# Attention with a symmetric score matrix: strips 0 and 1 follow 31 and 30 at the change of phases, and first-phase transfers are placed later

### Which function is being tuned?

```python
def reference(x, W, b, weight):          # x (8, 4096, 1024)
    n = layernorm(x)
    f = einsum('bsd,hd->bsh', n, W) + b
    e = einsum('bih,bjh->bij', f, f) + clip(abs(j - i), 0, 10) * 0.01
    x = x + einsum('bij,bjh->bih', softmax(e, axis=-1), f)
    n = layernorm(x)
    scale = maximum(mean(abs(weight)), 1e-5)
    w_ternary = clip(round(weight / scale), -1, 1)
    return x + einsum('bsi,oi->bso', n, w_ternary * scale)
```

### What was edited?

The first pass over the weights moves from chunks 1 and 2 to chunks 2 and 3, the second from chunks 3 to 5 to chunks 4 to 6, and their rooms `fst` from a chunk of fT to rooms of f_sb. 24 of the 28 f transposes are spread over chunks 2 to 6 and four are in chunk 7. The second phase takes strips 31, 30, 0, 1, 29, 2, 28, ...; `eB2`, `p1` and `pTb` take other rooms; strips 0 and 1 are loaded earlier in ScalarE's program; the maxima are copied from PSUM to `mrow` before the wait for the columns; the spread tile has two buffers, and the spread for the fourth strip stands ahead of the first `sub` of the loop; the quantised weights are loaded one strip later.

```diff
-F_DMA = {1: range(0, 1), 2: range(1, 4), 3: range(4, 8), 4: range(8, 13),
-         5: range(13, 20), 6: range(20, 28)}
+F_DMA = {2: range(0, 2), 3: range(2, 5), 4: range(5, 10), 5: range(10, 16),
+         6: range(16, 24)}
 N_FDMA = 28
 F_AT = {c: spread(list(F_DMA[c]), c) for c in F_DMA}
-ABS_AT = {1: spread([0, 1, 2], 1), 2: spread([3, 4, 5, 6, 7], 2)}
-SCALE_AT = score_groups(3)[0]
-Q_AT = {3: spread([0, 1, 2], 3), 4: spread([3, 4, 5], 4), 5: spread([6, 7], 5)}
-ORD = [31, 30]
-for _k in range(15):
-    ORD += [_k, 29 - _k]
+F_AT[7] = {(31, 0): [24], (31, 3): [25], (31, 6): [26], (30, 1): [27]}
+ABS_AT = {2: spread([0, 1, 2], 2), 3: spread([3, 4, 5, 6, 7], 3)}
+SCALE_AT = score_groups(4)[0]
+Q_AT = {4: spread([0, 1, 2], 4), 5: spread([3, 4, 5], 5), 6: spread([6, 7], 6)}
+ORD = [31, 30, 0]
+for _k in range(14):
+    ORD += [_k + 1, 29 - _k]
+ORD += [15]
...
-        fst = [at(chunk_room(6) + i * 4 * KiB, D, F32, f"fst{i}")
+        fst = [at(R_F + (24 + 2 * i) * 2 * KiB, D, F32, f"fst{i}")
...
-              at(chunk_room(4), S, F32, "eB2")]
+              at(chunk_room(2), S, F32, "eB2")]
...
-                at(chunk_room(3), S, BF16, "p1")]
+                at(chunk_room(4), S, BF16, "p1")]
...
-              at(chunk_room(2), S, BF16, "pTb")]
+              at(chunk_room(5), S, BF16, "pTb")]
...
+        spr = [misc(P, F32, f"spr{i}") for i in range(2)]
+        mrow = misc(P, F32, "mrow")
...
             def spread_negm(t):
-                if t > 1:
-                    eng.wait_ge(p_mr, t - 1)
-                eng.tensor_scalar(tmp[:, :], idf[:, :], 0.0, negm[:, I:I + 1],
-                                  ALU.mult, ALU.add).then_inc(v_tmp, 1)
+                if t > 2:
+                    eng.wait_ge(p_mr, t - 2)
+                eng.tensor_scalar(spr[t % 2][:, :], idf[:, :], 0.0,
+                                  negm[:, I:I + 1], ALU.mult,
+                                  ALU.add).then_inc(v_tmp, 1)
             def sub(t):
+                eng.wait_ge(p_mr, t)
+                eng.tensor_copy(mrow[:, :], MB[:, 0:P]).then_inc(v_mc, 1)
+                eng.wait_ge(v_mc, t)
                 eng.wait_ge(d_col[t % 3], col_no(t))
-                eng.wait_ge(p_mr, t)
-                mbv = MB[:, 0:P].unsqueeze(1).broadcast_to([P, n, P])
+                mbv = mrow[:, :].unsqueeze(1).broadcast_to([P, n, P])
                 eng.tensor_tensor(dst, dst, mbv, ALU.add).then_inc(v_sub, 1)
...
-                if t + 2 < NST:
+                if 1 <= t < NST - 2:
                     sub(t + 2)
...
                 if t + 3 < NST:
                     spread_negm(t + 3)
+                if t == 0:
+                    sub(2)
...
-                if (tiles[0], h) == (24, 0):
-                    eng.wait_ge(v_wq, NH)
...
                 elif t == 2:
-                    eng.wait_ge(p_er, SIDX[(28, 5)] + 1)
+                    eng.wait_ge(p_er, SIDX[(28, 3)] + 1)
+                    upto = SIDX[(28, 0)]
+                elif t == 3:
                     upto = SIDX[(28, 0)]
...
+                        if g == (28, 3):
+                            load(2)
                         if g == (28, 5):
                             exp_row(1)
+                            load(3)
                         if g == (28, 6):
-                            load(2)
                             exp_col(1)
-            load(3)
...
                 else:
-                    eng.wait_ge(v_sub, t - 1)
-                eng.transpose(MB[:, 0:P], tmp[:, :],
+                    eng.wait_ge(v_mc, t - 1)
+                eng.transpose(MB[:, 0:P], spr[t % 2][:, :],
...
             def f_trans(s):
+                if s == 24:
+                    eng.wait_ge(v_wq, NH)
...
             for s in range(4, 12):
                 x_load(s)
-            ft_load(0)
-            ft_load(1)
             for c in range(1, NCH):
...
+                if c == 1:
+                    ft_load(0)
+                    ft_load(1)
...
             res_load(0)
-            for k in range(2):
-                eng.wait_ge(d_qs[k], two_no(NH - 2 + k))
-            for i in newest(N_SC - 1):
-                eng.wait_ge(d_er[SLOT[i]], er_no(i))
-            eng.dma_start(wqT[:, :], wq_d[:, :]).then_inc(d_wq, 16)
             for t in range(NST):
                 if 2 <= t + 1 < NST:
                     ptrans(t + 1)
+                if t == 1:
+                    for k in range(2):
+                        eng.wait_ge(d_qs[k], two_no(NH - 2 + k))
+                    for i in newest(N_SC - 1):
+                        eng.wait_ge(d_er[SLOT[i]], er_no(i))
+                    eng.dma_start(wqT[:, :], wq_d[:, :]).then_inc(d_wq, 16)
```

More of the change, by code:

```diff
@@ L256, in build_nc @@
          v_ng, v_tmp, v_sub, v_l, v_rl, v_o1, v_l2, v_fin, v_tot, v_scale,
-         v_lt, v_wq) = [
+         v_lt, v_wq, v_mc) = [
             sem("v_" + n) for n in (
@@ L260, in build_nc @@
                 "fold", "ng", "tmp", "sub", "l", "rl", "o1", "l2", "fin",
-                "tot", "scale", "lt", "wq")]
+                "tot", "scale", "lt", "wq", "mc")]
         a_ln, a_rs, a_te, a_fT, a_er, a_abs, a_row, a_col = [
@@ L737, in exp_row @@
                 elif t == 1:
-                    eng.wait_ge(p_er, SIDX[(28, 3)] + 1)
+                    eng.wait_ge(p_er, SIDX[(28, 4)] + 1)
                 else:
@@ L749, in exp_col @@
                 if t == 1:
-                    eng.wait_ge(p_er, SIDX[(28, 2)] + 1)
+                    eng.wait_ge(p_er, SIDX[(28, 5)] + 1)
                 else:
@@ L776, in load @@
                     upto = N_SC - 1
-                if t <= 3:
+                if t <= 4:
                     for i in newest(upto):
@@ L1120, in ft_load @@
                     eng.wait_ge(a_abs, n - 1)
+                else:
+                    eng.wait_ge(g_cast, NH)
                 c = n % NH
```

### What does the profiler show before the change?

How to read it: one execution, slowest core, us unless ns; L and a number is a source line. 1 busy time by engine, 2 the same in 40 slices (tenths; PEclk the granted TensorE clock), 3 DMA queues, 4 the chain that set the end, 5 groups by cost and what they waited for, 6 DMA issues and landing times.

```text
span 987.5 us, 14947 instructions; the slowest of 8 cores (982.7 to 987.5 us)
## 1 busy us (share of the span) xinstructions
PE 931.0 (94%) x4570; PEld 451.5 (46%) x4636; DVE 539.0 (55%) x878; ACT 310.4 (31%) x477; POOL 242.7 (25%) x304
## 2 busy tenths in 40 slices
PE   7989889999999997759999999999999999999997
PEld 6744344444444444324444444444444444444443
DVE  5657558878776377045645454453544535354332
ACT  4645434343433444032233032222313213232200
POOL 5111121313132122030332133032223314223210
PEclk9999899999999999869999999999999999999998
DMA  9689879999594279999989999999999998998341
GB/s 283 213 217 240 223 195 259 269 246 265 126 228 156 75 234 208 243 300 220 236 214 241 200 228 242 217 216 247 218 224 220 233 229 201 246 211 191 98 83 65
DMA packets 254398, 208.88 MB, mean 212 GB/s; under 512 B 161776, under 2 KB 225648, under 8 KB 252016
## 3 DMA queue, kind: packets, MB, share of 16 engines
q1 hardware_dynamic: 174976, 106.20, 48.4%
q10 hardware_dynamic: 68592, 67.11, 27.8%
q0 software_dynamic: 10752, 34.61, 11.0%
HBM read 115.35 MB, written 53.48 MB: 171 GB/s over the span
## 4 chain that ended last, share of the span: by engine, by line
PE 84%; DMA 7%; issue 3%; DVE 2%; ACT 2%; SPq 1%; ACTq 0%; DVEq 0%
PE pb L1069 43%; PE pb L936 19%; PE pb L988 11%; PE pb L919 9%; DMA eB<-escr 4%; DMA fst<-ft 3%; DMA xe<-x 1%; SPq L1103 1%; DVE cmax L457 0%; PE pb L897 0%; SPq L1090 0%; PE pb L973 0%; ACT er L720 0%; PE pb L964 0%; DVE st L390 0%
## 5 line engine op out<-in xcount | busy, mean ns | idle before, releaser
L936 PE MATMUL pb<-fT 128*128 128x512 bf16 (+3 forms) x1152 | 233.8, 363 | 1.0 <-ACT fT L702 1.0
L1069 PE MATMUL pb<-f,pTa 128*128 128x512 bf16 x1002 | 229.7, 382 | 2.7 <-DVE tmp L482 1.6
L1069 PE MATMUL pb<-f,pTb 128*128 128x512 bf16 x1003 | 230.0, 382 | 1.1
L936 PEld LDWEIGHTS pb<-fT 128*128 128x128 bf16 x1152 | 110.3, 98 | 117.8 <-issue 3.9
L602 DVE SCALAR_TENSOR_TENSOR o<-pb,st,xres 128x512 f32<-128x512 f32 x64 | 48.0, 751 | 206.3 <-PE pb L1069 204.3
L1069 PEld LDWEIGHTS pb<-f,pTa 128*128 128x128 bf16 x1024 | 100.9, 100 | 120.4 <-issue 4.8
L1069 PEld LDWEIGHTS pb<-f,pTb 128*128 128x128 bf16 x1024 | 101.0, 100 | 119.1 <-issue 3.5
L336 POOL DMA_DIRECT2D escr<-er x144 | 78.8, 548 | 289.3 <-ACT er L720 194.4
L450 DVE TENSOR_REDUCE rm<-er 128x1 f32<-128x512 f32 (+2 forms) x144 | 92.1, 640 | 70.3 <-ACT er L720 65.1
L919 PE MATMUL pb<-ln1T,WT 128*128 128x512 bf16 (+1 forms) x628 | 116.4, 343 | 11.4 <-ACT fT L702 9.4
L720 ACT COPY er<-pb 128x512 f32<-128x512 f32 (+2 forms) x144 | 78.2, 550 | 137.1 <-PE pb L936 108.0
(11 more groups left out here) (80 smaller groups left out, 461.6 us busy)
## 6 DMA issues: line engine op xcount, KB each, us to landing
escr<-er POOLq DMA_DIRECT2D x120, 256.0 KB, 5.7
xres<-x SPq DMA_DIRECT2D x32, 512.0 KB, 7.6
out<-outb SPq DMA_DIRECT2D x32, 512.0 KB, 6.6
xb<-x SPq DMA_DIRECT2D x27, 512.0 KB, 6.1
fst<-ft SPq DMA_DIRECT2D x16, 512.0 KB, 7.7
wst<-wt SPq DMA_DIRECT2D x8, 512.0 KB, 13.2
eB<-escr ACTq DMA_DIRECT2D x2, 1984.0 KB, 22.8
eB<-escr ACTq DMA_DIRECT2D x2, 1920.0 KB, 22.7
```

What stands on the lines that cost most here:

```text
L936: inst = eng.matmul(bk[:, 0:n].rearrange("p (a x) -> p a x", x=P), fT4[:, I, h, :], fT4[:, 4 * cc:4 * cc + n // P, h, :], start=(h == 0), ...
L1069: inst = eng.matmul(bank[2 * (t % 2) + nb][:, :], pT[t % 2][:, j * P:(j + 1) * P], f_sb[:, j * D + nb * 512:j * D + (nb + 1) * 512], start ...
```

### What were the times without the change?

| | |
|---|---|
| median of 3 runs | 991.59 us (987.36 to 992.22) |
| the profiled execution's own time | 989.13 us |
| its span, slowest core | 987.5 us |
| TensorE matmul busy | 931.0 us (94%) |
| VectorE busy | 539.0 us (55%) |
| ScalarE busy | 310.4 us (31%) |
| GpSimd busy | 242.7 us (25%) |
| HBM read and written | 115.35 MB, 53.48 MB |

### Did it help?

Run time went down by 1.7%.

The changed kernel takes 973.96 us (972.41 to 975.88, 4 runs) against 991.69 us of the kernel before beside it: a ratio of 0.9829, 95% interval 0.9810 to 0.9848, or 17.7 us less.

The account below looks back on a forecast made before the run. The prediction took TensorE as fed all the time except at the weight waits in score chunks 1 and 2 and at the change of phases. 991.6 - 10 - 10 gave about 971 us, range 960 to 984 us.

Parts of the forecast that it names:

- The first step: Score chunks 1 and 2: ScalarE's wait for feed-forward weights before emptying PSUM goes; idle time and clock give about 10 us.
- The 12.4 us of idle time: TensorE idle from 60 to 131 us, 4.75 + 7.61 us; most of it was expected back.
- the clock's loss: From 60 to 131 us, granted clock 0.93 costs about 7% of 58.6 us busy, 4 us; half expected back.
- fed everywhere else: Outside the weight waits in chunks 1 and 2 and the change of phases, TensorE is fed all the time.
- The old wait goes: Change of phases: TensorE's little transpose no longer waits 15.6 us for the spread queued behind strip 0's addition on VectorE.
- No new wait in chunk 7: Chunk 7: the four late f transposes put there cause no new wait.
- The term of 10 us for the change of phases: Earlier spread, maxima copied out and strip 0 asked for about 13 us earlier give 10 us of the 15.6 us wait.
- The prediction's warning: Change of phases: DMA full (1.12); strip 1's load, second transpose and quantised weights compete, so not all is gained.
- The maxima's early copy: Change of phases: copying the maxima out, with the spread ahead and strip 0 asked for earlier, removes the 15.6 us wait.
- The strongest way to the other side: Earlier column loads delay two probability strips' transposes and quantised weights some 20 us, weights' stalls move to chunk 3: about 998 us.

### Why was the prediction right in the total and half right in its parts?

Forecast was a time of 971 us, 10 us from the first phase and 10 us from the change of phases. Measured were 973.96 us against 991.69 us. The main cause is the first phase: with its part of the change alone the kernel took 981.77 us, a ratio of 0.9894 (0.9860 to 0.9928), about 10 us less. The part at the change of phases alone took 986.4 us, 0.9935 (0.9909 to 0.9961), about 6 us less. Multiplied, the two give 0.9830; the whole measured 0.9829. The traces say the same: as a mean of the eight cores the last chunk of scores begins 9.2 us earlier, from there to the eighth strip of the second phase it takes 7.4 us less, and the rest takes 452.8 us in both kernels.

- The first step, that ScalarE would no longer wait for weight transfers while TensorE needs it, held. ScalarE empties the banks that TensorE fills. From 60 to 170 us TensorE waited 4.2 to 9.6 us for its copies of f, over the cores of the kernel before; with the transfers asked for later and spread over 28 groups, it waited at most 0.7 us for them, up to 210 us. The DMA engines stayed as busy (0.97 and 0.99 against 0.91 and 0.99): what changed is who waited for them.
- The 10 us for the first step came out right with parts that were not, and that is in part luck. The 12.4 us of idle time held a wait of 2.84 us for the weights' scale, which the change only moves from chunk 3 to chunk 4. On the core of the page 7.1 us of idle time were saved, and all of the clock's loss, about 4 us, came back, not half of it. The forecast also took TensorE to be fed everywhere else; it stood 9.6 us in the first 60 us, which the change leaves alone (chunk 1's scores begin at 56.2 us before and 55.9 us after, as a mean of the cores).
- "The old wait goes" held: TensorE's wait behind strip 0's addition, 14.8 to 18.2 us over the cores, is 3.5 us on one core and gone on the others. The maxima whose spread it waited for were strip 29's, the fourth strip of the old order, and not strip 1's as the forecast has it.
- "No new wait in chunk 7" failed, though not for the four late transposes that the prediction looked at: with them moved to chunk 6 the wait was still there, 6.4 to 18.2 us. ScalarE both issues the loads and copies the scores out of PSUM. With strip 1's load moved ahead of the last score copies, its issue held ScalarE for 11.6 to 15.6 us on seven cores, and TensorE stood 12.2 to 16.2 us at the fold of the maxima. With that load put back behind the copies no core waited longer than 7.4 us there. On most cores the old wait had become a new one at an earlier place.
- The term of 10 us for the change of phases was mis-sized: 6 us by the ratio, 7.4 us by the traces. Removing the new wait alone brought nothing (973.49 us), nor did bringing strip 0's addition forward alone (975.76 us); both together 969.92 us. Behind the first wait lay a second path as long: residual rows queued behind a transpose, the addition (4.3 us), the exponentials (3.6 us) and GpSimd's sums (13 us). With both gone the issue of the next load held ScalarE for 11.23 us. The prediction's warning that the full DMA engines would take some of the gain was right, but it named transfers that compete; here it is the time that an engine stands while it issues with the DMA engines full (a share of 1.20 from 360 to 390 us on core 7 of the changed kernel). How much of what is left is the volume of data and how much the order was not tried.
- The maxima's early copy was counted as part of what removes the wait. It was not needed: without it the kernel took 971.00 us, 0.9803 (0.9764 to 0.9841), and no core waited for the addition, since TensorE had been held in chunk 7. Its price was not in the prediction: the additions went from 70.9 to 88.3 us and GpSimd's tree of sums from 77.3 to 101.2 us, and the turn of strip 0 took 19.9 us with the copy and 17.5 us without it. These 2.4 us are part of what the term of 10 us lacks.
- The strongest way to the other side, 998 us, did not come. That a stall only moves held in part at the change of phases. The weights' stalls did not move to chunk 3, and TensorE waited for no transpose of the first two probability strips and not for the quantised weights. The stall that moved went to a place where it cost less than it saved.

### What carries over to other kernels?

The issue of a transfer is work for the engine that issues it, here 12 to 16 us for 128 KB shortly after 2 MB: put it behind everything that others wait for on that engine. (An engine that has nothing else to do was not tried.) When a wait at the border of two phases is removed, follow the next two chains to the same point before counting the gain, and look at all cores: the one on the page was the one without the new wait. Before idle time in a stretch is counted as gain, look for waits in it that the change only moves out of the stretch. A late transfer that holds up an engine which empties banks is cheap to mend, by asking for it where the same data is not yet urgent.

### What did the runs show of the hardware?

- Issuing a DMA from ScalarE took 0.33 us at best, and up to 18.00 us for the first part of strip 1's load (128 KB), 7.3 us after the 1984 KB of strip 0's columns had been issued from the same engine (core 7, with the maxima read from PSUM). The Trainium skill says on its page "DMA: Bandwidth & Descriptors", in "Issuing engines are not separate DMA queues", that the sequencer's time to start a DMA is usually small beside the DMA. This case is an exception by its traces: 12.53 us of issue on core 7 of the kernel after, and the engine's compute behind it stood still.
- Same program, same work, and one core of eight had an issue of 2.54 us where the others had 11.56 us or more. On that core SyncE's issue of the first transpose ahead of it took 6.99 us, on the others 8.89 to 16.85 us. It is not a property of the core: with the four transposes in chunk 6, core 2 had 11.76 us and core 4 the short one, 5.74 us. What makes it so is open.
- VectorE's addition and GpSimd's sums slow each other when the addition's second operand lies in SBUF and not in PSUM. With the maxima in SBUF, GpSimd's first sum for strip 0 took 7.04 us on core 7, with an addition of 4.16 us beginning 0.8 us before it; with the maxima in PSUM, in the same place, 3.83 us. Over the kernel the additions were 2848 against 2288 ns each and GpSimd's small sums 1125 against 860 ns. The Trainium skill has the rule on "SBUF — State Buffer", "Who interferes with whom": a VectorE instruction with two SBUF inputs contends with a GpSimd instruction that reads SBUF, one with at most one SBUF input (outside the modes that use both ports) does not. The traces agree with it, by these numbers.
- What a wait costs in clock does not follow its length. On core 7 of the kernel after, a wait of 13.15 us that ended at 390.0 us was followed by a granted clock of 0.85 from 390 to 410 us and 1.00 from 410 to 430 us. With the load later and the addition ahead the clock was 1.00 from 390 to 410 us and 0.83 from 410 to 430 us, with waits of 2.90 and 2.35 us in that stretch: the two short waits cost it as much clock as the long one.
